# Another setup, written-out ends and a scaling moved to VectorE in a four-layer graph network

### Which function is being tuned?

```python
# layer 0
agg = einsum('bij,bjf->bif', adj, x) / maximum(sum(adj, -1), 1e-6)
x = layernorm(relu(concat([x, agg]) @ W0.T) + x)
# layer 1: H = (adj != 0), w = first row of adj, De = H.sum(nodes), Dn = H @ w
conv(v, W) = (1/Dn) * (H @ ((1/De) * (H.T @ (v @ W.T)))) + b
x = layernorm(conv(layer_norm(relu(conv(x, W1)), gamma, beta), W2) + x + x)
# layer 2
x = layernorm(adj @ (x @ W + b) / sum(adj, -1) + x)
# layer 3: attention, masked where adj <= 0.5, softmax over axis 1, elu
x = layernorm(elu(softmax(mask(leaky(x@W@a1 + (x@W@a2).T)), axis=1) @ (x @ W)) + x)
```

### What was edited?

1. The constant rows (column sums of the weights, `beta @ W2`, `a @ W3`) were matmuls with broadcast columns as the stationary operand. They become sums along the free axis on VectorE, with W2, Wl2 loaded also in the other layout, and transposes of the resulting columns on TensorE. The buffers `w2_raw`, `w2_gamma`, `w2_centred` become one, `w2_g`; the loads' one semaphore becomes three.
2. The nodes of graph 0 are loaded by themselves, ahead of the group's others, and the identity ahead of the first adjacency.
3. On TensorE, VectorE, ScalarE and GpSimd the first and the last graphs are written out as `fill()` and `drain()`, each call in its own place; `step` runs the graphs between.
4. `scale_l0` moves from GpSimd to VectorE.
5. The order and the lags in `step` are other ones on all four engines.

```diff
             sp.dma_start(xt_in[:, 0, 0], x_t[0][:, 0]).then_inc(x0_loaded, 16)
             for c in range(KT):
                 sp.dma_start(w0_raw[:, c], w0_t[:, c]).then_inc(w0_loaded[c], 16)
+            sp.dma_start(identity[:], ident).then_inc(ident_loaded, 16)
             load_adj(0)
-            sp.dma_start(identity[:], ident).then_inc(ident_loaded, 16)
+            sp.dma_start(x_in[:, 0, 0], x[0][:, 0]).then_inc(x00_loaded, 16)
+            sp.dma_start(w1[:], w1_t).then_inc(w1_loaded, 16)
             sp.dma_start(xt_in[:, 0, 1:GROUP], x_t[0][:, 1:GROUP]).then_inc(xt_loaded[0], 16)
-            sp.dma_start(x_in[:, 0], x[0]).then_inc(x_loaded[0], 16)
-            sp.dma_start(w1[:], w1_t).then_inc(w1_loaded, 16)
+            sp.dma_start(x_in[:, 0, 1:GROUP], x[0][:, 1:GROUP]).then_inc(x_loaded[0], 16)
...
-            def constant_rows():
-
-                pe.wait_ge(an_ready, GROUP)
-                pe.wait_ge(late_loads, 16 * LATE)
-                for c in range(HT):
-                    pe.matmul(bank_conv2[:, 0:F], beta_col[:, c:c + 1].to_broadcast([P, P]),
-                              w2_raw[:, c], start=(c == 0), stop=(c == HT - 1))
-                for a in range(2):
-                    for c in range(KT):
...
-                column_sums(bank_l2[:, F:2 * F], wl2, wl_sums_made)
-                column_sums(bank_l3[:, F:2 * F], wl3, wl_sums_made)
+            def w2_constant_rows():
+
+                pe.wait_ge(w2_cols_made, 2)
+                for c in range(KT):
+                    pe.transpose(chunk(bank_sh, c), w2_cols[:, c:c + 1].to_broadcast([P, P]), identity[:])
+                for c in range(KT):
+                    mm = pe.transpose(chunk(bank_conv2, c), w2_cols[:, KT + c:KT + c + 1].to_broadcast([P, P]),
+                                      identity[:])
+                mm.then_inc(rows_made, 1)
+
+            def layer_constant_rows():
+
+                pe.wait_ge(wl_cols_made, 1)
                 pe.wait_ge(an_ready, GROUP)
+                for i, psum in enumerate((bank_l2, bank_l3)):
                     for c in range(KT):
+                        pe.transpose(chunk(psum, c), wa_cols[:, i, c:c + 1].to_broadcast([P, P]), identity[:])
+                    for c in range(KT):
+                        mm = pe.transpose(chunk(psum, KT + c), wl_sums[:, i, c:c + 1].to_broadcast([P, P]),
+                                          identity[:])
+                mm.then_inc(wl_rows_made, 1)
...
             def step(s):
+                stage(l2_product, s, 6)
+                stage(l0_project, s, 2)
                 stage(conv1_aggregate, s, 3)
+                stage(l3_aggregate, s, 7)
                 stage(adjacency, s, 0)
-                stage(l3_aggregate, s, 7)
...
                 stage(conv1_product, s, 3)
                 stage(conv2_product, s, 4)
-                stage(l2_product, s, 5)
-                stage_begun(l0_project, s, 1)
-            l0_project(0)
-            first_degree_rows()
-            run(step, 11, 7)
...
+            fill()
+            for s in range(11, 63):
+                step(s)
+            drain()
...
+            def weighted_sums(out, w, row, products):
+
+                for c in range(KT):
+                    ins = dve.tensor_tensor_reduce(products[:, c], w[:, c], row, 1.0, 0.0,
+                                                   ALU.mult, ALU.add, out[:, c:c + 1])
+                return ins
...
+            def layer_columns():
+                dve.wait_ge(wl_loaded, 6 * 16)
+                for a in range(2):
+                    weighted_sums(wa_cols[:, a], wl3, attn_row[:, a], junk[:, a])
+                dve.tensor_reduce(wl_sums[:, 0], wl2_t[:], AX.X, ALU.add)
+                dve.tensor_reduce(wl_sums[:, 1], wl3_t[:], AX.X, ALU.add).then_inc(wl_cols_made, 1)
...
+            def scale_l0(g):
+                made(dve, rstd_ready["l0"], g)
+                made(dve, adj_kept, g)
+                freed(dve, sx_done, g)
+                scaled(s_l0[:, g % 2], adj_sb[:, g % 8, 0:P], "l0", g, s_l0_ready)
...
-            def scale_l0(g):
-                made(pool, rstd_ready["l0"], g)
-                made(pool, adj_kept, g)
-                freed(pool, sx_done, g)
-                scaled(s_l0[:, g % 2], adj_sb[:, g % 8, 0:P], "l0", g, s_l0_ready)
```

More of the change, by code:

```diff
@@ new lines, in drain @@
+            def drain():
+                adjacency(63)
+                l0_project(61)
+                conv1_aggregate(60)
+                l2_product(57)
+                l0_aggregate(61)
+                conv2_aggregate(59)
+                l3_aggregate(56)
+                conv1_product(60)
+                l3_product(56)
+                l2_aggregate(58)
+                l3_sources(57)
+                conv2_product(59)
+                l0_project(62)
+                conv1_aggregate(61)
+                l2_product(58)
+                conv2_aggregate(60)
+                l0_aggregate(62)
+                l3_aggregate(57)
+                l2_aggregate(59)
+                conv1_product(61)
+                l3_product(57)
+                conv2_product(60)
+                l3_sources(58)
+                l0_project(63)
+                conv1_aggregate(62)
+                l2_product(59)
+                l0_aggregate(63)
+                conv2_aggregate(61)
+                l3_aggregate(58)
+                l2_aggregate(60)
+                conv1_product(62)
+                l3_product(58)
+                l3_sources(59)
+                conv1_aggregate(63)
+                conv2_product(61)
+                l2_product(60)
+                conv1_product(63)
+                conv2_aggregate(62)
+                l3_aggregate(59)
+                l2_aggregate(61)
+                l3_sources(60)
+                conv2_product(62)
+                l3_product(59)
+                l2_product(61)
+                conv2_aggregate(63)
+                l3_aggregate(60)
+                l2_aggregate(62)
+                conv2_product(63)
+                l3_sources(61)
+                l3_product(60)
+                l2_product(62)
+                l3_aggregate(61)
+                l2_aggregate(63)
+                l3_sources(62)
+                l3_product(61)
+                l2_product(63)
+                l3_aggregate(62)
+                l3_sources(63)
+                l3_product(62)
+                l3_aggregate(63)
+                l3_product(63)
@@ L745, in step, with fill @@
[L745 to L751, removed]
+            def fill():
+                round_xt(0)
+                round_w0(0)
+                round_w0(1)
+                edge_weights(0)
+                keep_pb(0)
+                round_xt(1)
+                round_xt(2)
+                edge_weights(4)
+                keep_adj(0)
+                round_w1()
+                keep_adj(1)
+                scale_w2()
+                keep_adj(2)
+                keep_adj(3)
+                variance(0, "l0")
+                keep_pb(1)
+                keep_adj(4)
+                round_xt(3)
+                keep_adj(5)
+                variance(1, "l0")
+                round_z(0)
+                keep_pb(2)
+                keep_adj(6)
+                round_w2()
+                round_xt(4)
+                round_z(1)
+                keep_adj(7)
+                relu_u(0)
+                edge_weights(8)
+                variance(0, "l1a")
+                variance(2, "l0")
+                relu_u(1)
+                keep_pb(3)
+                round_xt(5)
+                round_sh(0)
+                variance(1, "l1a")
+                round_z(2)
+                variance(3, "l0")
+                keep_pb(4)
+                round_xt(6)
+                variance(0, "l1b")
+                round_sh(1)
+                round_z(3)
+                keep_adj(8)
+                round_wl()
+                relu_u(2)
+                keep_adj(9)
+                round_ax(0)
+                variance(2, "l1a")
+                relu_u(3)
+                variance(4, "l0")
+                variance(3, "l1a")
+                keep_pb(5)
+                variance(1, "l1b")
+                round_sh(2)
+                round_xt(7)
+                keep_adj(10)
+                variance(5, "l0")
+                round_z(4)
+                round_ax(1)
+                round_sh(3)
+                scale_x3(0)
+                variance(2, "l1b")
+                round_z(5)
+                leaky(0)
+                relu_u(4)
+                exp_att(0)
+                variance(4, "l1a")
+                round_ax(2)
+                scale_x3(1)
+                keep_pb(6)
+                round_ax3(0)
+                variance(3, "l1b")
+                round_xt(8)
+                leaky(1)
+                relu_u(5)
+                variance(6, "l0")
+                variance(5, "l1a")
+                exp_elu(0)
+                round_ax(3)
+                exp_att(1)
+                round_sh(4)
```

(214 more changed lines are left out.)

829 lines of the change are left out of this document (678 added, 151 removed).

### What did one profiled run look like?

How to read it: one execution, slowest core, us unless ns; L and a number is a source line. 1 busy time by engine, 2 the same in 40 slices (tenths; PEclk the granted TensorE clock), 3 DMA queues, 4 the chain that set the end, 5 groups by cost and what they waited for, 6 DMA issues and landing times.

```text
span 609.8 us, 16541 instructions
## 1 busy us (share of the span) xinstructions
PE 579.3 (95%) x3944; PEld 529.8 (87%) x3944; DVE 543.9 (89%) x2303; ACT 490.0 (80%) x1563; POOL 465.7 (76%) x832
## 2 busy tenths in 40 slices
PE   4879999999999999999999999999999999999972
PEld 2658999999999999999999999999999999999862
DVE  3498899999999999999999999999999999898882
ACT  2366788888888888888888888888888888888764
POOL 1367888888888888888888888888887888886641
PEclk9899999999999999999999999999999999999995
DMA  8503012220402223130212313040221312000000
GB/s 286 167 1 107 17 70 53 71 88 4 140 17 71 89 71 88 52 107 2 96 62 72 88 70 88 6 152 3 71 88 69 89 60 64 36 3 27 11 35 35
DMA packets 18094, 41.53 MB, mean 68 GB/s; under 512 B 4304, under 2 KB 4816, under 8 KB 18000
## 3 DMA queue, kind: packets, MB, share of 16 engines
q1 hardware_dynamic: 18000, 40.48, 20.5%
HBM read 32.05 MB, written 8.42 MB: 66 GB/s over the span
## 4 chain that ended last, share of the span: by engine, by line
PE 83%; POOL 6%; issue 5%; DVE 2%; SPq 2%; DMA 1%; ACT 1%; POOLq 0%; DVEq 0%; ACTq 0%
PE bank_l L468 9%; PE bank_conv L468 9%; PE bank_conv L469 9%; PE bank_l L469 9%; PE bank_conv L471 9%; PE bank_l L471 9%; PE bank_agg L491 8%; PE bank_sh L491 8%; PE bank_l L491 4%; PE bank_l L486 4%; PE bank_adj L461 2%; POOL rstd_l L1171 2%; PE bank_adj L542 2%; DMA wl<-in_w_l 1%; POOL s_l1a L1176 1%
## 5 line engine op out<-in xcount | busy, mean ns | idle before, releaser
L1171 POOL TENSOR_TENSOR rstd_l<-var_eps_l,minus_half 128x1 f32<-128x1 f32 x192 | 123.0, 651 | 38.4 <-ACT squares_l L700 38.3
L700 ACT ACTIVATE squares_l<-y,shift_l 128x256 f32<-128x256 f32 x128 | 64.5, 504 | 24.9 <-DVE shift_l L776 24.9
L468 PE MATMUL bank_l<-wl_hi,ax_hi 128*128 128x256 f32 x256 | 72.8, 305 | 3.6 <-DVE ax_lo L1023 2.8
L1171 POOL TENSOR_TENSOR rstd_l1a<-var_eps_l1a,minus_half 128x1 f32<-128x1 f32 x64 | 36.4, 568 | 46.8 <-ACT squares_l1a L700 46.8
L491 PEld LDWEIGHTS bank_sh<-s_l1a,h 128*128 128x128 f32 x512 | 66.9, 191 | 5.7 <-POOL s_l1a L1176 2.6
L491 PE MATMUL bank_sh<-s_l1a,h 128*128 128x128 f32 x512 | 67.9, 276 | 1.5 <-POOL s_l1a L1176 1.5
L469 PE MATMUL bank_l<-wl_lo,ax_hi 128*128 128x256 f32 x256 | 67.2, 285 | 0.0
L468 PE MATMUL bank_conv<-w_hi,sh_hi 128*128 128x256 f32 x256 | 64.3, 283 | 0.0
L469 PE MATMUL bank_conv<-w_lo,sh_hi 128*128 128x256 f32 x256 | 64.1, 283 | 0.0
L700 ACT ACTIVATE squares_l1a<-h,shift_l1a 128x512 f32<-128x512 f32 x64 | 46.4, 725 | 19.2 <-DVE shift_l1a L776 19.2
L1226 POOL TENSOR_TENSOR xt_lo<-xt_in,xt_hi 128x256 fp32r<-128x256 f32 x64 | 48.2, 754 | 17.3 <-ACT xt_hi L617 17.3
(11 more groups left out here) (134 smaller groups left out, 2095.9 us busy)
## 6 DMA issues: line engine op xcount, KB each, us to landing
x_in<-in_x_nodes SPq DMA_DIRECT2D x16, 512.0 KB, 4.6
out_x<-out_st SPq DMA_DIRECT2D x16, 512.0 KB, 5.5
xt_in<-in_x_feats SPq DMA_DIRECT2D x15, 512.0 KB, 3.7
a_in<-in_adj_rows SPq DMA_DIRECT2D x16, 256.0 KB, 5.8
at_in<-in_adj_cols SPq DMA_DIRECT2D x16, 256.0 KB, 5.7
deg_row<-degrees_dram SPq DMA_DIRECT2D x15, 256.0 KB, 4.8
w_raw<-in_w_t SPq DMA_DIRECT2D x2, 256.0 KB, 3.1
w<-in_w_t SPq DMA_DIRECT2D x1, 512.0 KB, 7.4
```

The source lines that it names most:

```text
L468: pe.matmul(psum, hi[c], w_hi[:, c], start=(c == 0), stop=False)
L700: act.activation(squares[n][:, r], Y[n][:, r], ACT.Square, scale=WIDTH[n] ** -0.5, bias=shift[n][:, r:r + 1], accum_out=var_eps[n][:, r:r ...
L1171: pool.tensor_tensor(rstd[n][:, r:r + 1], var_eps[n][:, r:r + 1], minus_half[:], ALU.pow).then_inc(rstd_ready[n], 1)
```

### What were the times without the change?

| what | before |
| --- | --- |
| time, median of 3 runs | 613.69 us (608.91 to 614.3) |
| the profiled execution's own time | 611.55 us |
| its span in the trace | 609.8 us |
| busy: TensorE, VectorE, ScalarE, GpSimd | 579.3, 543.9, 490.0, 465.7 us |
| mean granted clock of TensorE, share of full | 0.986 |
| chain that ended last, share of TensorE | 83% |

### What happened to the run time?

The edit saved 0.85% of the run time.

| what | before | after |
| --- | --- | --- |
| time, median of 20 runs | 613.68 us (608.91 to 615.13) | 607.79 us (605.86 to 609.1) |
| the profiled execution's own time, its span | 611.55, 609.8 us | 606.92, 604.3 us |
| ratio, 95% interval | | 0.9915 (0.9898 to 0.9932) |

The change makes the kernel 5.9 us faster by the medians, 0.85% by the ratio, which is not the quotient of the two medians and lies some 0.1% off it. So a part of the 5.9 us can be the clock; the two profiled executions are both at 0.986, and the changed one's span is 5.5 us shorter.

The account below looks back on a forecast made before the run. The prediction took TensorE to bound the middle of the run and to stay the bound. Setup 6, fill about 4 and drain 3 us sum to 13; 613.7 - 13, rounded, gives 601 us, range 591 to 614.

Parts of the forecast that it names:

- The change leaves that product work as it is, so it can win only at the ends: Middle, 100 to 500 us: TensorE, busy 399.89 of 400 us, is the bound; gains come only from idle 14.0 and 15.9 us.
- Setup, 6 us saved: TensorE's constant rows: matmuls of 9.3 us give way to twelve 128x128 transposes of about 3.3 us, saving 6 us.
- Fill, 4 us of idle time won: First 60 us: written-out order, with graph 0's nodes loaded by themselves, takes about 4 of TensorE's 14.0 idle us.
- Drain, 3 us: Last 35 us: written-out order takes 3 of TensorE's 15.9 idle us; the chain behind the last product stays.
- The scaling, at most 15.8 us more on VectorE: Middle stretch: 46 scalings of 0.344 us move from GpSimd, bringing VectorE to at most 394.6 of 400 us, hardly below TensorE.
- The way to the other side: VectorE keeps most of its 21 us of waits, becomes the bound, loses 14 us; slower by over 1%: chance 0.17.
- A worse wait pattern in the new order: Added to VectorE as the bound, whose 14 us eat the 13 won, it brings the time to 620 us.
- 13 us from the ends: Sum of the predicted gains at the run's start and end: setup 6, fill about 4, drain 3 us.
- a middle that would not move: Steady stretch, 8.70 us per graph: TensorE expected to stay the bound, its product work unchanged.

### Why was the prediction half right?

**The main cause of the measured outcome.** The kernel gets 5.9 us faster (613.68 to 607.79 us, ratio 0.9915), and more than half of that is the place of its tiles in SBUF, not what the change was made for. The kernel before, untouched but for its tiles at the addresses that they have in the changed kernel, took 608.26 us, ratio 0.9947 (0.9918 to 0.9976). The changed kernel with every tile put back to its address in the kernel before took 612.82 us, ratio 0.9997 (0.9980 to 1.0014): nothing is left of the gain. The new setup needs other buffers, which moves the weights of the second convolution and of layers 2 and 3 down by 4096 bytes and every graph tile up by 2112. At the new addresses three groups of matmuls of 256 columns show 277 to 279 ns in place of 283 to 284, and in the middle of the run a graph of the old order takes 8.634 us in place of 8.702.

The two runs don't add up to one price: the addresses are worth 0.5% in the old order and 0.8% in the new one. In the new order the visible wait of TensorE for `wh`, the attention's scores that GpSimd scales, also differs, 1.8 us at the new addresses and 4.1 at the old. And the changed kernel with only the column sums of its setup left out has its tiles at the new addresses and its product at the quick pace (1.37 us for the second convolution's, against 1.44 at the old addresses), but a wait for `wh` of 4.1 us, and took 612.07 us, ratio 0.9998. So in the new order the quick addresses are not enough to keep the gain: the wait has to stay small as well. Why it does in the one kernel and not in the other is open.

**What the rest adds up to.** All that the change does besides is worth nothing at the old addresses (0.9997) and some 0.3% at the new ones (0.9915 against 0.9947). In the profiled executions the changed kernel is 4.8 us ahead at graph 8 of the 64 (when ScalarE rounds its second convolution's aggregate), loses 1.3 us over the next 49 graphs and wins 2.0 us after them: 5.5 us. The 1.3 us hide two opposite parts. The old order at the same new addresses takes 8.634 us per graph, 0.068 less than at the old ones, which is 3.3 us won over 49 graphs. The new order at these addresses takes 8.728, 0.094 more, which is 4.6 us lost, nearly all that the fill wins. So by this account the ends give 6.8 us, the addresses 3.3, and the new order takes 4.6 back, which makes 5.5.

The lost part hangs on one place in TensorE's order. There TensorE transposes `wh`, right behind an aggregate. With that transpose alone moved behind the next product, the kernel took 602.91 us, ratio 0.9844 (0.9822 to 0.9866), and 8.650 us per graph: 0.078 of the 0.094 came back. With the scaling given back to GpSimd the visible waits for `wh` grew from 1.8 to 4.5 us and the kernel took 610.12 us.

Why `wh` comes late is not shown. GpSimd makes it behind six other operations, the first of which waits for ScalarE's squares of layer 1a, and GpSimd stands idle for that for longer; first before, then after, 100 to 500 us:

```profile
L1171 POOL TENSOR_TENSOR rstd_l1a<-var_eps_l1a,minus_half 128x1 f32<-128x1 f32 x46 | 26.1, 568 | 29.7 <-ACT squares_l1a L700 29.7
L1935 POOL TENSOR_TENSOR rstd_l1a<-var_eps_l1a,minus_half 128x1 f32<-128x1 f32 x45 | 26.1, 580 | 77.5 <-ACT squares_l1a L841 77.5
```

But the same six stand ahead of `wh` in the kernel before, GpSimd has 31.1 us of scaling less to do in this stretch, and with the transpose moved its idle time there was still 76.1 us. That chain was not tried by itself.

**Point by point.**

- "The change leaves that product work as it is, so it can win only at the ends", read from TensorE's 399.89 busy us of 400: this step failed. Busy time counted overlapping matmuls as one full engine, and the engine could go faster: the same instructions at other addresses take 0.068 us less per graph, with TensorE busy 399.74 of 400 us. And the new order brought short waits that busy time hardly shows: 0.094 us more per graph, 4.6 us over 49 graphs, where the gaps between busy stretches are 1.8 us in 400. The Trainium skill, page "Trainium Kernel Development and Optimization", section "Performance Expectations", says that matmul busy time is a bad metric for how close a kernel is to its roofline, because matmuls are pipelined; these two runs agree: 399.89 and 399.74 us stand beside 8.702 and 8.634 us per graph.
- Setup, 6 us saved: right in size. TensorE's constant rows went from 9.3 to 2.4 us, 6.9 saved. But put into the old order alone, the new setup made the kernel slower (616.05 us, ratio 1.0056), though it brings the quick addresses with it: TensorE stood 5.7 us for VectorE's sums and graph 8 came 4.9 us later. Only together with the written-out fill did it come with a lead.
- Fill, 4 us of idle time won: this step failed too, and it is the largest miss of the sum: 10 us were forecast for setup and fill together, and 4.8 came. TensorE's idle time in the first 100 us rose from 14.0 to 16.1 us. Of the 6.9 us from the setup that leaves 4.8, the lead at graph 8. The sums on VectorE are not the reason: with them left out graph 8 came at 102.9 us, against 102.0. The waits of the changed fill are for the first weights (7.7 us, before 6.5), for ScalarE's copies of the first adjacency products (2.7, before 0.5) and for VectorE to have read the first graph's first layer out of its bank (1.9). Which of these could be had was not tried, so why the fill didn't get shorter stays open.
- Drain, 3 us: 2.0 from graph 57 to the end, right in direction and a third short.
- The scaling, at most 15.8 us more on VectorE and no cost while TensorE is the bound: right as a bound. It takes 278 ns, 12.8 us in the stretch; alone, in the old order, it gave 613.56 us, ratio 1.0024 (0.9999 to 1.0048).
- The way to the other side, VectorE as the new bound with 14 us lost: it did not come. With the transpose moved, VectorE was busy 395.11 us of 400 and the kernel was at its fastest. "A worse wait pattern in the new order" was named there and is what came, with 4.6 us lost in place of the named 620 us in all, and at one of GpSimd's results.

The forecast of 601 us thus had 13 us from the ends, 10 of them from setup and fill and 3 from the drain. They gave 6.8, 4.8 and 2.0. And it had a middle that would not move, which moved by 3.3 and 4.6 us in opposite ways. That the result still came out on the forecast side is in part luck: 3.3 of the 5.5 us come from addresses that the forecast did not think of.

### What carries over to other kernels?

When buffers are added, removed or resized, compare the mean duration of instructions that were not touched: here the order of declarations alone was worth half a per cent (ratio 0.9947), and an experiment that changes buffers needs a twin with the old addresses before its gain is put down to anything else. An engine that shows 100% busy is not thereby at its limit; measure the distance from one graph to the next. A reordered pipeline is best read by asking which short wait has come in each round: one call moved by one place was worth 4.9 us more, nearly as much as the whole change.

### What did the runs show of the hardware?

- The place of tiles in SBUF changes the pace of TensorE's matmuls, in both directions: with the same instructions the second convolution's middle group went from 284 to 277 ns, and the first layer's last group from 389 to 396. To within 2 ns the first pair came in all six kernels with the new addresses (277) and all three with the old ones (284), whatever their order. The commonest distance from graph to graph follows in the same nine kernels: 8.55 to 8.57 us and 8.64 us. Which property of the addresses does it (the weights moved by 4096 bytes, the graph tiles by 2112) was not tried.
- The Trainium skill, page "SBUF — State Buffer", section "SBUF: two separate sides", says that on the engines' side only the port pair that VectorE and GpSimd share causes contention, and that TensorE never waits on anyone. That does not foresee the effect of addresses on TensorE, which is measured here, and the measurement decides; whether it is contention at all no run here shows.
- The middle has more than one pattern for the same instructions: the changed kernel ran it at 8.728 us per graph, and at 8.827 when only the column sums of the fill were left out, with the visible wait for `wh` at 4.1 us in place of 1.8. Of the 49 distances from one graph to the next, 3 are over 9.1 us in the first and 12, one in every four, in the second.
- In the runs of the kernel before, the time goes with TensorE's mean granted clock: 613.3 to 614.5 us at 0.977, 608.2 to 609.2 us at 0.989.
